# One tile in 64 of the attention gather fetched row by row through SyncE's queue

**Profiler page.** One profiled execution on the slowest core, in us unless ns is written; L12 is line 12 of the kernel. 1 busy time (PEld: TensorE's weight loads), 2 busy tenths in 40 slices (PEclk: granted clock), 3 DMA queues, 4 the chain that ended last, 5 costly groups with the idle time before them and its releaser, 6 DMA issues. The chain is left out here.

```text
span 6396.7 us, 76387 instructions
## 1 busy us (share of the span) xinstructions
PE 3945.4 (62%) x19857; PEld 2953.2 (46%) x19857; DVE 3393.9 (53%) x9204; ACT 2402.2 (38%) x7580; POOL 3469.5 (54%) x3623
## 2 busy tenths in 40 slices
PE   5267676767677677673555555554555555555999
PEld 3145555555555555562343333343333333334566
DVE  5444444444444444452656665665666666557345
ACT  3222222222222222231445554554545454444221
POOL 3366666666666666645555555555555555552221
PEclk7578888888888888886666666666666666666999
DMA  3544544444545554433333443343333344433231
GB/s 106 178 135 140 141 142 140 137 142 139 140 140 141 142 142 141 138 91 103 108 112 106 115 117 109 108 115 113 112 109 113 104 113 114 114 106 108 84 94 40
DMA packets 332197, 766.66 MB, mean 120 GB/s; under 512 B 73506, under 2 KB 171908, under 8 KB 331626
## 3 DMA queue, kind: packets, MB, share of 16 engines
q0 software_dynamic: 202512, 593.49, 33.7%
q1 hardware_dynamic: 129242, 168.04, 7.8%
HBM read 712.42 MB, written 58.60 MB: 121 GB/s over the span
## 5 line engine op out<-in xcount | busy, mean ns | idle before, releaser
L1438 POOL DMA_INDIRECT gat_steps_rows<-table,edges x1708 | 1630.8, 955 | 1286.2 <-PE gat_steps_sum_ps L1875 580.3
L826 POOL DMA_INDIRECT flow_rows<-table,edges x1708 | 1623.1, 950 | 1058.6 <-issue 420.2
L1875 PE MATMUL gat_steps_sum_ps<-gat_steps_rows,gat_steps_onehot 128*128 128x264 f32 x3416 | 1132.1, 487 | 273.8 <-issue 201.6
L1173 PE MATMUL flow_sum_ps<-flow_rows,flow_onehot 128*128 128x256 bf16 x5124 | 839.2, 310 | 484.5 <-issue 251.4
L1875 PEld LDWEIGHTS gat_steps_sum_ps<-gat_steps_rows,gat_steps_onehot 128*128 128x128 f32 x3416 | 769.5, 237 | 488.7 <-issue 265.7
L899 DVE TENSOR_TENSOR acc<-flow_sum_ps,acc 128x256 f32 x854 | 360.3, 422 | 1132.0 <-PE flow_sum_ps L1173 545.5
L1173 PEld LDWEIGHTS flow_sum_ps<-flow_rows,flow_onehot 128*128 128x128 bf16 x5124 | 548.7, 112 | 692.4 <-issue 336.8
L1593 DVE TENSOR_TENSOR acc<-gat_steps_sum_ps,acc 128x264 f32 x854 | 369.0, 432 | 896.4 <-remote 609.2
L1741 ACT ACTIVATE gat_steps_rows<-gat_steps_rows 128x64 f32<-128x64 f32 x3408 | 827.2, 335 | 10.3 <-issue 10.3
L1821 PE MATMUL gat_steps_lanes_ps<-ident,gat_steps_score 128*64 128x128 f32 x214 | 73.6, 447 | 933.0 <-ACT gat_steps_score L1718 763.0
L1225 PE MATMUL flow_y_ps<-flow_w,flow_hid 128*128 128x256 f32 x1568 | 504.6, 453 | 186.0 <-issue 104.6
(11 more groups left out here) (382 smaller groups left out, 5863.0 us busy)
## 6 DMA issues: line engine op xcount, KB each, us to landing
gat_steps_drow<-drow SPq DMA_DIRECT2D x107, 512.0 KB
flow_rows<-table,edges POOLq DMA_INDIRECT x1708
gat_steps_rows<-table,edges POOLq DMA_INDIRECT x1708
expert_w<-in_L_ffn_w SPq DMA_DIRECT2D x16, 1024.0 KB
table<-start_parts SPq DMA_DIRECT2D x49, 192.0 KB, 1.8
table<-flow_row SPq DMA_DIRECT2D x49, 130.0 KB
gat_steps_self_row<-table SPq DMA_DIRECT2D x49, 130.0 KB
x_first<-in_x SPq DMA_DIRECT2D x49, 128.0 KB, 2.2
```

The lines of the kernel that those rows point to most:

```text
L826: nc.gpsimd.indirect_dma_start(out=rows[n % RING][:, t, :], out_offset=None, in_=g["table0"][:, :], in_offset=bass.IndirectOffsetOnAxis(ap ...
L1173: ins = t.matmul(sum_ps[i % 2][:, :], onehot[i // AHEAD % 2][:, i % AHEAD * T + u, :], rows[i % RING][:, u, part * D:(part + 1) * D], star ...
L1438: nc.gpsimd.indirect_dma_start(out=rows[w % RING][:, t, 0:RW], out_offset=None, in_=g["table1"][:, :], in_offset=bass.IndirectOffsetOnAxis ...
L1875: ins = t.matmul(sum_ps[(w * SPW + s) % BANKS][:, :], onehot[k][:, i, :], rows[r][:, i, :], start=(i == s * T), stop=(i == s * T + T - 1))
```

**Old kernel.**

| what | value |
|---|---|
| time, median of 3 | 6394.14 us (6391.16 to 6408.05) |
| profiled execution, its own time | 6398.5 us |
| its span in the trace | 6396.7 us |
| GpSimd busy | 3469.5 us (54%) |
| TensorE busy (matmul) | 3945.4 us (62%) |
| VectorE busy | 3393.9 us (53%) |
| ScalarE busy | 2402.2 us (38%) |
| mean share of the 16 DMA engines in the stretch 3200 to 5600 us | 0.39 to 0.40 |

**Task.**

```python
h = (x @ W).reshape(n, H, C)                       # 4 heads of 64
e = leaky_relu(al_src[src] + al_dst[dst], 0.2)
ee = exp(e - segment_max(e, dst)[dst])
alpha = ee / (segment_sum(ee, dst)[dst] + 1e-16)
out = segment_sum(h[src] * alpha[:, :, None], dst)
```

**Modification.** In the first stage the row numbers of the steps 31, 63, 95 and 127 of each 128 (their second tile) are also written to HBM. In the attention stage the second tile of these steps, where the step is at least 40 and below 853, is left out by GpSimd: 25 tiles, each the last (t = 15) of every fourth window. SyncE loads the 128 row numbers of such a tile, reads them eight at a time into registers, and starts one DMA of one row of the table for each, into a buffer of its own (two buffers); a tile is spread over four turns of SyncE's loop, 32 rows in each. When the slot of the ring is free, one DMA copies the buffer into the ring. ScalarE waits for the gathers less these tiles, and for the copies.

```diff
+SINGLE_AT = (31, 63, 95, 127)
+SINGLES = [q * P + p for q in range(SQ) for p in SINGLE_AT if 5 * W // T <= q * P + p < STEPS - 1]
 ...
+            sp.wait_ge(edges_in, 32 * SQ)
+            sp.dma_start(g["single_src"][:, :, :], src_s[SINGLE_AT[0]:SINGLE_AT[-1] + 1:pitch, :, P:2 * P]).then_inc(singles_out, 16)
 ...
+        single = [sb(f"single{k}", [P, RW]) for k in range(2)]
+        single_at = [sb(f"single_at{k}", [1, P], I32) for k in range(2)]
 ...
+        by_sync = [s * T + T - 1 for s in SINGLES]
+        AHEAD, BATCH = 6, 8
+        PART = -(-P // (BATCH * (AHEAD - 2))) * BATCH
 ...
         @block.gpsimd
                 if w >= RING and t % T == 0:
                     pool.wait_ge(summed, n // T - RING * SPW + 1)
+                if n in by_sync:
+                    continue
                 nc.gpsimd.indirect_dma_start(
 ...
         @block.sync
+            def number(j):
+                q, p = divmod(by_sync[j] // T, P)
+                if j >= 2:
+                    sp.wait_ge(single_in[(j - 2) % 4], 16 * P * ((j - 2) // 4 + 1))
+                sp.dma_start(single_at[j % 2][:, :], g["single_src"][SINGLE_AT.index(p), q:q + 1, :]).then_inc(single_at_in[j % 2], 16)
+
+            def lines(j, part):
+                if part == 0:
+                    sp.wait_ge(single_at_in[j % 2], 16 * (j // 2 + 1))
+                    if j >= 2:
+                        sp.wait_ge(placed, 16 * (j - 1))
+                for at in range(part * PART, min((part + 1) * PART, P), BATCH):
+                    _, numbers = nc.values_load_multi_w_load_instructions(
+                        single_at[j % 2][0:1, at:at + BATCH], engines=[sp.engine], min_val=0, max_val=NB * P - 1,
+                        skip_runtime_bounds_check_because="a node's number")
+                    for p, number_ in enumerate(numbers, at):
+                        sp.dma_start(single[j % 2][p:p + 1, :], g["table1"][bass.ds(number_, 1), :]).then_inc(single_in[j % 4], 16)
+
+            def place(j):
+                w, t = divmod(by_sync[j], W)
+                sp.wait_ge(single_in[j % 4], 16 * P * (j // 4 + 1))
+                at_least(sp, summed, (w - RING) * SPW + (t // T) + 1)
+                sp.dma_start(rows[w % RING][:, t, 0:RW], single[j % 2][:, :]).then_inc(placed, 16)
+
+            def singles(w):
+                for j, n in enumerate(by_sync):
+                    if n // W == w + 1:
+                        place(j)
+                        if j + 2 < len(by_sync):
+                            number(j + 2)
+                for j, n in enumerate(by_sync):
+                    part = w - (n // W + 1 - AHEAD)
 ...
+                    if 0 <= part < AHEAD - 2:
+                        lines(j, part)
 ...
             for w in range(2, NW):
                 load(w, w % 2)
+                singles(w)
 ...
             def scores(w, k, r, trips):
-                act.wait_ge(rows_in[r], trips * (16 * W) - 16 * (W - tiles_of(w)))
+                theirs = sum(n // W <= w and n // W % RING == r for n in by_sync)
+                act.wait_ge(rows_in[r], trips * (16 * W) - 16 * (W - tiles_of(w)) - 16 * theirs)
+                if any(n // W == w for n in by_sync):
+                    act.wait_ge(placed, 16 * sum(n // W <= w for n in by_sync))
```

More of the change, by code:

```diff
@@ L280, in start_phase @@
         masks_out = sem("masks_out")
+        singles_out = sem("singles_out")
         span_in = sem("span_in")
@@ L336, in _ @@
                     sp.dma_start(g["x"][:, m * SET + i, :], a["x"][bass.ds(at, P), :]).then_inc(x_in[m], 16)
+            sp.wait_ge(edges_in, 32 * SQ)
+            pitch = SINGLE_AT[1] - SINGLE_AT[0]
+            assert all(p == SINGLE_AT[0] + i * pitch for i, p in enumerate(SINGLE_AT))
+            sp.dma_start(g["single_src"][:, :, :], src_s[SINGLE_AT[0]:SINGLE_AT[-1] + 1:pitch, :, P:2 * P]).then_inc(singles_out, 16)
             with nc.allow_non_contiguous_dma(reason="the ends of each tile"):
@@ L362, in _ @@
             sp.wait_ge(masks_out, 16 * 7)
+            sp.wait_ge(singles_out, 16)
         @block.vector
@@ L1361, in gat_steps_phase @@
         flags_in = [sem(f"flags_in{k}") for k in range(2)]
+        single_at_in = [sem(f"single_at_in{k}") for k in range(2)]
+        single_in = [sem(f"single_in{k}") for k in range(4)]
+        placed = sem("placed")
         onehot_t_ready = sem("onehot_t_ready")
@@ L1430, in gat_steps_phase @@
         LAST_TICK = begins(NB - 1) + STAGES
+        by_sync = [s * T + T - 1 for s in SINGLES]
+        AHEAD, BATCH = 6, 8
+        PART = -(-P // (BATCH * (AHEAD - 2))) * BATCH
+        assert all(b // W - a // W >= AHEAD - 2 for a, b in zip(by_sync, by_sync[1:])) and by_sync[0] >= (AHEAD - 2) * W
         @block.gpsimd
@@ L1464, in store @@
                 sp.dma_start(g["ends_x"][bass.ds(at, P), D:2 * D], tile_at(g["acc"], k, RA)[:, 0:D]).then_inc(stored, 16)
+            def number(j):
[27 more added lines that the diff above has]
+                    part = w - (n // W + 1 - AHEAD)
+                    if w == 0 and part > 0:
+                        for early in range(part):
+                            lines(j, early)
+                    if 0 <= part < AHEAD - 2:
+                        lines(j, part)
             with nc.allow_non_contiguous_dma(reason="the gate's 8 columns"):
@@ L1470, in _ @@
                     sp.dma_start(t, src).then_inc(gates_in, 16)
+            number(0)
+            number(1)
             fetch(0)
             load(0, 0)
+            singles(0)
             load(1, 1)
+            singles(1)
             for w in range(2, NW):
                 load(w, w % 2)
+                singles(w)
                 for k in range(NB):
@@ L2302, in program @@
              "ends": nc.dram_tensor("ends", [2, 1 + SQ * P * T], F32).ap(),
+             "single_src": nc.dram_tensor("single_src", [len(SINGLE_AT), SQ, P], I32).ap(),
              "flags": nc.dram_tensor("flags", [NW, 4 * H * W], F32).ap(),
```

**Forecast.** The prediction took GpSimd not to set the period: its ring is full and it waits for slots, mostly ending with TensorE's sums. 6394 - 0 (gathers saved) + 7 (late stores and fetches) = 6401 us, range 6370 to 6500.

**After the run.** The edit cost 5.0% of the run time.

| | before | after |
|---|---|---|
| time, median | 6406.47 us (6370.65 to 6428.38) | 6721.03 us (6701.51 to 6740.36) |
| ratio after / before, with its 95% interval | | 1.0498 (1.0472 to 1.0524) |
| span of the profiled execution | 6396.7 us | 6736.9 us |
| waits of SyncE's queue, 3200 to 5600 us | 1117.0 us | none |

The kernel is slower by 5.0%, about 315 us, and nearly all of it arises in the attention stage: from its first gather to its last sum it took 2,957 us in the trace of before and takes 3,288 us (331 us of the 340 us between the two spans). The distance between two windows (from one copy of the scores by ScalarE to the next) was 27.1 us in the mean and is 30.6 us (windows 10 to 100).

What follows compares the result with a forecast made beforehand.

Steps and rivals of the forecast that it cites:

- the price of SyncE's turn: SyncE in the attention stage: small transfer 0.44 us median, with register work 16 to 24 us of rows per window.
- the exception that keeps the range open upward: Attention stage: over 0.8 us a row, SyncE paces it; 2 us more in 100 windows gives 6600 us; slower overall 0.38.
- the judgement: SyncE's queue: it waits long today, so 16 us of rows fits into the window and 24 us nearly fills it.
- The allowance of 0 to 50 us for late stores and fetches: SyncE's loop: stores and next block's fetch come late where it waits for its copy's slot; likeliest 7 us.
- The gain put at 0: GpSimd in the attention stage: 31 us of issue saved only lengthens the 3.76 us wait behind by 1.25 us; 0 us gained.

**Why the prediction was wrong.**

**The main cause.** The kernel got 5.0% slower because SyncE's program became the longest in the attention stage. The 3,200 one-row transfers with their register work take it 2,588 us, 25.9 us in each turn of its loop, beside 5.0 us for everything else in a turn (masks, flags, destinations, blocks). A window took 27.1 us before and takes 30.6 us now, as long as SyncE's turn of 30.9 us within 1%. The stage grew by 331 us in the traces; 315 us were measured between the medians. In a stretch of 2,400 us SyncE stood still for 1,758 us before, in gaps over 2 us, and has no such gap now. With as many bytes in 4 transfers of consecutive rows for a tile, instead of 128 of one row, the kernel took 6401 us, 0.24% less than before, so neither the bytes nor the copies cost anything that shows. With the rows issued behind the block's fetch it stayed at 6737 us, and the lateness went to another load. This is a limit and not a price for each row: with 96 rows of a tile SyncE is just full (6381 us), with 64 it waits again (6206 us).

**The step that failed: the price of SyncE's turn.** The prediction put the rows of a window at 16 to 24 us, 0.5 to 0.75 us each, from an issue of 0.44 us and register work; the lower figure was to fit and the upper nearly to fill the window, beside the window's own loads and stores. A row took 0.81 us in the mean, the 32 of a window 25.9 us, and with the other 5.0 us that is more than the 27.1 us of a window. The mechanism stood in the text, as the exception that keeps the range open upward: over 0.8 us a row SyncE paces the stage. That threshold was too high as well: with 5.0 us for the rest, 22.1 us are left for 32 rows, 0.69 us each (an estimate from these figures), so the upper end of the prediction's own price was already over the limit. Nor did the waits read from SyncE's queue bear the judgement out: 1,117 us of 2,400 us are 12.6 us in a window, less than the 16 us that were to fit. Counted by gaps SyncE had 19.9 us free in a window, so 16 us fitted and 24 us didn't.

The issue wasn't what had been priced too low: its record has 0.23 us in the median, less than the 0.44 us assumed. What was priced too low is the rest. Of the 2,588 us the issues' records are 786 us, the register instructions 606 us, the loads of row numbers 198 us, and the gaps between records 997 us. The register instructions, 0.03 to 0.04 us in the median, take up to 1.4 us, and they do so mostly beside gathers. A part of 32 rows beside 2 gathers took 16.49 us, 0.52 us a row, and one beside 23 gathers 32.80 us, 1.02 us a row. Inside the parts it takes 0.51 us in the mean from one issue to the next where no gather started in the 1.3 us before, and 1.16 us where one did. That the gathers cause it is inferred from this, from the fit over the 100 parts (0.92 us more for each gather that starts meanwhile, about the 0.95 us that a gather keeps GpSimd busy) and between the kernels (a row costs 0.81 us where 0.51 gathers start in a microsecond beside it, and 0.86, 0.91 and 1.05 us at 0.57, 0.58 and 0.63 in the kernels with 64 rows, with 96, and with 64 and all gathers). No run took the gathers away, and by what they would hold up SyncE's register instructions stays open. The Trainium skill, in "Perfetto Trace Analysis", section "DMA Instruction — HWDGE (DVE, Sync)", says that the record of such a DMA spans waiting for the descriptor generator and using it, and leaves out the data's movement. The trace is in keeping with it: one transfer of 32 rows has a record of 0.42 us in the median, one of a single row 0.23 us.

**The allowance of 0 to 50 us for late stores and fetches** was of the right kind: ScalarE did wait for the next block's rows, 624.9 us in the whole stage. But it was sized as a delay, and was the sign of an engine that never catches up.

**The gain put at 0.** For these 25 tiles that was nearly right: left out by GpSimd with nothing in their place they gave 18.6 us (0.29%), not 31 us. The reason given, that GpSimd only waits for slots and doesn't set the period, was wrong. In the kernel before GpSimd starts ten to sixteen gathers back to back in a window, twelve or fourteen in two windows of three, then waits. The signals of TensorE's last sums, on which VectorE and GpSimd both wait, come only behind such a run: the next recorded signal is 2.6 us after the run's last gather in the median of 100 runs. In one window of the kernel before, for example, TensorE's last matmul of the sums is recorded as ended at 4030.84 us, the last gather ends at 4034.50 us, and VectorE and GpSimd go on at 4036.82 and 4036.95 us (timeline of the kernel before):

```profile
4029.68 1.16 PE L1875 MATMUL gat_steps_sum_ps<-gat_steps_rows,gat_steps_onehot 128*128 128x264 f32 x4 [3.07 <-issue]
...
4033.55 0.95 POOL L1438 DMA_INDIRECT gat_steps_rows<-table,edges  x1 [0.30 <-issue]
4036.82 0.43 DVE L1593 TENSOR_TENSOR acc<-gat_steps_sum_ps,acc 128x264 f32 x1 [6.56 <-remote]
...
4036.95 0.94 POOL L1438 DMA_INDIRECT gat_steps_rows<-table,edges  x1 [2.46 <-remote]
```

GpSimd's wait of 2.46 us there, ahead of tile 12, was that signal; I read it as slack. With tile 11, inside the run, left out of 101 of the 107 windows the kernel took 1.9% less (1.2 us for each gather); with tile 15, which stands before the other wait, 0.36% less. The change took tile 15.

**What no step had.** With half of its rows SyncE fits the window, and two such kernels came out faster than before. With 64 rows of each tile issued and copied the kernel took 6206 us. With 64 rows of each tile issued and GpSimd gathering everything the kernel took 6157 us, 4.3% less than before. So the 5.0% may have such a gain hidden in it. What differs in the traces is where GpSimd's second wait of a window falls. Where it fell ahead of tile 10, 12 or 14, it and the wait ahead of the next window's first tile came to 4.1, 6.6 and 8.9 us together in the kernel before (9, 23 and 37 of 90 windows). With 64 rows and all gathers it fell ahead of tile 8 in 41 windows and of tile 10 in 18, and the two came to 4.5 and 4.6 us. Here are the first gathers of its runs (timeline of GpSimd, 64 rows and all gathers; the seven that follow each at about 1.25 us are left out):

```profile
4000.20 0.95 POOL L1456 DMA_INDIRECT gat_steps_rows<-table,edges  x1 [2.33 <-PE gat_steps_sum_ps L1933]
...
4011.99 0.95 POOL L1456 DMA_INDIRECT gat_steps_rows<-table,edges  x1 [2.08 <-remote]
...
4024.32 0.94 POOL L1456 DMA_INDIRECT gat_steps_rows<-table,edges  x1 [2.63 <-PE gat_steps_sum_ps L1933]
...
4036.12 0.94 POOL L1456 DMA_INDIRECT gat_steps_rows<-table,edges  x1 [2.03 <-remote]
```

From 4000.20 to 4024.32 a window takes 24.12 us, of which 16 gathers are 20 us. Why the second wait comes earlier with the issues, and why a signal of TensorE comes only behind a run, is open: no run took the two apart, and that the gain comes from the place of the wait is read from the traces and not tested.

**What to carry to other kernels.**

Before work is moved to an idle queue, the length of its whole turn is to be compared with the window, at the price that a row has with its register work in the real loop, and not at the price of one issue: 0.44 us were taken for the issue, a row took 0.81 us, and an engine that had stood still for 73% of the time was full. Moving one 1.25 us gather to 128 single-row issues cost the other engine 104 us of its program; the Trainium skill, in "DMA: Bandwidth & Descriptors", section "SWDGE vs HWDGE vs iDMA", gives irregular transfers to GpSimd, and the 104 us against 1.25 us bear that out here. An engine that waits a little in each window isn't off the path by that alone: leave out one instruction ahead of the wait and one ahead of the other wait, in every window, and compare.

**What the runs showed of the hardware that was not expected.**

- A one-row transfer of 1,040 bytes issued by SyncE, with its row number from a register, took 0.52 us of its queue beside 2 gathers in 16.49 us, and 1.02 us beside 23 in 32.80 us. The time isn't in the issue alone (0.23 us in the median): the register instructions ahead of it, 0.03 to 0.04 us in the median, take up to 1.4 us.
- The completion signals of TensorE's sums came late while GpSimd started gathers back to back: in the kernel before the next recorded signal comes 5.7 us after the end of the matmul of a window's last sums in the mean, and 0.05 us after that of its first sums (the trace has 683 of the 854 signals, and the ends of matmuls are modelled). VectorE takes the last sums over 2 us after their matmul in 82 of 90 windows.
- 1,600 extra transfers whose data nobody uses made the kernel 4.3% faster. As a remedy this is no more than a hint that the way the runs of gathers break up may be worth more than the 25 gathers.
